# A vision tower on one core: the background products by groups of 32 weight columns, in pieces of two token tiles

**Trace summary.** How to read it: one execution, slowest core, us unless ns; L and a number is a source line. 1 busy time by engine, 2 the same in 40 slices (tenths; PEclk the granted TensorE clock), 3 DMA queues, 4 the chain that set the end, 5 groups by cost and what they waited for, 6 DMA issues and landing times.

```text
span 5231.6 us, 213261 instructions
## 1 busy us (share of the span) xinstructions
PE 5018.2 (96%) x85252; PEld 2396.9 (46%) x85252; DVE 1419.4 (27%) x3211; ACT 4576.1 (87%) x4826; POOL 355.3 (7%) x1608
## 2 busy tenths in 40 slices
PE   3799999999999999999999999999999999999994
PEld 2344444444444444444444444444444444444442
DVE  7204101253113521135211441114411153000325
ACT  0799999999899998999989999899989999899991
POOL 0000000000000000000000000000000000000000
PEclk7899999999999999999999999999999999999996
DMA  2312211231221321222221321222221231211212
GB/s 89 69 29 49 54 31 29 43 104 22 43 43 29 104 36 29 43 64 69 36 53 19 99 48 22 55 42 73 54 41 31 43 102 18 44 31 31 54 20 66
DMA packets 109546, 256.23 MB, mean 49 GB/s; under 512 B 18254, under 2 KB 78105, under 8 KB 104985
## 3 DMA queue, kind: packets, MB, share of 16 engines
q1 hardware_dynamic: 108720, 243.58, 20.7%
HBM read 139.34 MB, written 104.17 MB: 47 GB/s over the span
## 4 chain that ended last, share of the span: by engine, by line
PE 94%; DVE 3%; issue 1%; ACT 1%; DMA 1%; SPq 0%; ACTq 0%; POOL 0%; POOLq 0%; DVEq 0%
PE S L880 43%; PE PO L895 43%; PE S L809 2%; PE S L797 1%; PE S L802 1%; PE S L847 1%; PE S L826 1%; PE S L800 1%; PE S L833 1%; ACT E L480 0%; DVE DX L659 0%; DVE XN L554 0%; DVE QB L610 0%; DVE QSH L617 0%; DVE RF L623 0%
## 5 line engine op out<-in xcount | busy, mean ns | idle before, releaser
L480 ACT ACTIVATE E<-S 128x1024 f32<-128x1024 f32 (+1 forms) x4800 | 4569.4, 1068 | 543.7 <-PE S L880 541.8
L880 PE MATMUL S<-QA,KA 98*32 98x512 bf16 (+1 forms) x44352 | 3025.4, 357 | 62.7 <-DMA QA<-shift_scratch 33.3
L895 PE MATMUL PO<-E,VST 128*32 128x256 f32 (+1 forms) x38400 | 3069.6, 387 | 1.1 <-ACT E L480 0.3
L880 PEld LDWEIGHTS S<-QA,KA 98*32 98x32 bf16 x44352 | 922.9, 96 | 1604.5 <-ACT E L480 1226.4
L895 PEld LDWEIGHTS PO<-E,VST 128*32 128x32 f32 x38400 | 1150.0, 110 | 793.9 <-issue 76.7
L448 POOL COPY VST<-VH 128x16 f32 (+1 forms) x1600 | 352.1, 220 | 4768.9 <-PE PO L895 4613.3
L718 DVE COPY OB<-PO 128x512 f32<-128x512 f32 x64 | 44.3, 692 | 952.5 <-PE PO L895 952.5
L610 DVE TENSOR_SCALAR QB<-S,BQK 128x448 f32<-128x448 f32 (+1 forms) x112 | 76.7, 685 | 443.6 <-PE S L809 443.2
L809 PE MATMUL S<-XNT,WQK 128*128 128x224 f32 x448 | 149.9, 425 | 40.3 <-DVE QB L610 39.8
L659 DVE RECIPROCAL DX<-DX 128x3138 f32<-128x3138 f32 x8 | 158.1, 19767 | 19.0 <-DMA DX<-o_scratch 15.3
L571 DVE COPY H<-S 128x512 f32<-128x512 f32 (+1 forms) x56 | 35.5, 634 | 451.6 <-PE S L797 451.1
(11 more groups left out here) (82 smaller groups left out, 1276.9 us busy)
## 6 DMA issues: line engine op xcount, KB each, us to landing
qk_scratch<-PARTS SPq DMA_DIRECT2D x48, 784.5 KB, 5.6
QA<-qk_scratch SPq DMA_DIRECT2D x384, 98.1 KB
KA<-qk_scratch SPq DMA_DIRECT2D x384, 98.1 KB
o_scratch<-OB SPq DMA_DIRECT2D x64, 392.5 KB, 3.2
h_scratch<-H SPq DMA_DIRECT2D x8, 1600.0 KB, 5.7
v_scratch<-VRES SPq DMA_DIRECT2D x8, 1600.0 KB, 5.5
VH<-v_scratch SPq DMA_DIRECT2D x64, 200.0 KB, 6.2
H<-h_scratch SPq DMA_DIRECT2D x8, 1600.0 KB, 8.8
```

Source lines behind the costliest of these rows:

```text
L480: nc.scalar.activation(E[u][0:rows, 0:n * w].rearrange("p (n w) -> p n w", w=w), S[(par + ktp + u) % 2][0:rows, 0:n, 0:w], ACT.Exp, scale= ...
L880: last = nc.tensor.matmul(S[(par + kt + u) % 2][c:e, j, 0:w], KA[par][:, kt * P + c:kt * P + e], QA[par][:, q0 + j * w:q0 + (j + 1) * w], ...
L895: last = nc.tensor.matmul(PO[bank][32 * j:32 * j + 32, at:at + pw], VST[(par + kt) % 2][0:r, :], E[u][0:r, j * pw:(j + 1) * pw], start=kt ...
```

**Starting point.**

| what | before |
|---|---|
| time, median of 3 runs | 5228.55 us (5225.11 to 5229.68) |
| the profiled execution | 5233.42 us, its span 5231.6 us |
| TensorE matmul (PE) busy | 5018.2 us, 96% |
| TensorE weight load (PEld) busy | 2396.9 us, 46% |
| ScalarE (ACT) busy | 4576.1 us, 87% |
| VectorE (DVE) busy | 1419.4 us, 27% |
| the chain that ended last | PE 94%, DVE 3% |
| mean granted clock | 0.978 |

**Computes.**

```python
h = patches(x) @ W.T + b                   # 8 images, 56 x 56 patches of 48 values, 128 channels
h = concat(cls_tok, cls, h)                # N = 3138 tokens per image
qkv = layernorm(h) @ Wqkv.T + bqkv         # 8 heads of 16 channels
q, k = rope(q), rope(k)
attn = softmax(q @ k.T * 16 ** -0.5) @ v   # per image and head: 3138 x 3138
h = h + attn @ Wproj.T + bproj
y = layernorm(h)
s = softmax(mean(y, tokens) @ Wg + bg); e = argmax(s)      # one of 16 experts per image
h = h + s[e] * (y @ We[e] + be[e])
```

**Change tried.** A piece now has two token tiles instead of four, so a stage has 13 pieces instead of 7 (`NG`), and they are spread over nearly all steps of a head. Each product of a piece is split into four matmuls of 32 weight columns by `by_quads`, transposes too, which become plain float32 matmuls with the identity as moving operand. The embedding's 51 contracted rows are padded with zero rows to 65; the zero rows come from memory sets at the start and, for later images, by a load of their own (`zero_scratch`). The attention's division, formerly one reciprocal and one multiplication over 3138 columns, goes in 13 pieces, the first two ahead of the projection and piece g + 2 behind projection g; the projection waits for its own piece.

```diff
-GROUPS = [(g, min(4, NT - 4 * g)) for g in range(-(-NT // 4))]
+TG = 2
+GROUPS = [(g, min(TG, NT - TG * g)) for g in range(-(-NT // TG))]
...
-CW = 448
-NC = N // CW
-CHUNKS = [(c * CW, CW if c < NC - 1 else N - CW * (NC - 1)) for c in range(NC)]
-CMAX = CHUNKS[-1][1]
+CMAX = TG * P
+CHUNKS = [(c * CMAX, min(CMAX, N - c * CMAX)) for c in range(NG)]
+
+KE = 65
...
-A_AT = {h: dict(zip((2, 5, 8, 11, 14, 17, 20), range(NG * h, NG * h + NG))) for h in range(5)}
-C_AT = {5: dict(zip((10, 12, 14, 16, 18, 20, 22), range(0, NG))),
-        6: dict(zip((2, 5, 8, 11, 14, 17, 20, 22), range(NG, 2 * NG + 1))),
-        7: dict(zip((3, 7, 9, 12, 14, 17, 20, 22), range(2 * NG + 1, NCP)))}
+EARLY = (1, 2, 4, 5, 7, 8, 10, 11, 13, 14, 16, 18, 20)
+SPREAD = (1, 3, 5, 7, 9, 10, 12, 14, 16, 18, 20, 21, 23)
+A_AT = {h: dict(zip(EARLY if h == 0 else SPREAD, range(NG * h, NG * h + NG))) for h in range(5)}
+C_AT = {5: dict(zip((2, 3, 5, 6, 8, 9, 11, 12, 14, 15, 17, 18, 20), range(0, NG))),
+        6: dict(zip(EARLY + (22,), range(NG, 2 * NG + 1))),
+        7: dict(zip((3, 5, 6, 8, 9, 11, 12, 14, 15, 17, 18, 20, 21, 23), range(2 * NG + 1, NCP)))}
...
+            nc.gpsimd.memset(DX[0:KE, :], 0.0).then_inc(rows_ready, 1)
...
-            def attention_job(turn):
-
-                dve.wait_ge(den_in, OLOADS * 16 * (turn + 1))
-                cc.link(nc.vector.reciprocal(DEN[:], DEN[:]), turn)
-                dve.wait_ge(num_in, OLOADS * 16 * (turn + 1))
-                nc.vector.tensor_tensor(NUM[:], NUM[:], DEN[:], ALU.mult).then_inc(attn_ready, 1)
-                dve.wait_ge(h_in, 16 * turn + 16)
-                cc.link(nc.vector.tensor_tensor(H[:], H[:], BP[:, None, :].to_broadcast([P, NT, C]), ALU.add), turn, apart=True)
+            def attention_job(turn, g):
+
+                s, w = CHUNKS[g]
+                t, n = TG * g, GROUPS[g][1]
+                if g == 0:
+                    dve.wait_ge(den_in, OLOADS * 16 * (turn + 1))
+                cc.link(nc.vector.reciprocal(DEN[:, s:s + w], DEN[:, s:s + w]), turn)
+                if g == 0:
+                    dve.wait_ge(num_in, OLOADS * 16 * (turn + 1))
+                nc.vector.tensor_tensor(NUM[:, s:s + w], NUM[:, s:s + w], DEN[:, s:s + w],
+                                        ALU.mult).then_inc(attn_ready, 1)
+                if g == 0:
+                    dve.wait_ge(h_in, 16 * turn + 16)
+                cc.link(nc.vector.tensor_tensor(H[:, t:t + n, :], H[:, t:t + n, :],
+                                                BP[:, None, :].to_broadcast([P, n, C]), ALU.add), turn, apart=g < 2)
...
+                    if g < NG - 2:
+                        attention_job(turn, g + 2)
...
+            def by_quads(bank, at, weights, moving):
+
+                m, w = weights.shape[-1], moving.shape[-1]
+                for c in range(0, m, QUAD):
+                    e = min(c + QUAD, m)
+                    last = nc.tensor.matmul(bank[c:e, at:at + w], weights[:, c:e], moving, start=True, stop=True)
+                return last
+
...
-                            last = nc.tensor.matmul(bank[0:r, at:at + C], XS[:, t * P:t * P + r], WE[:],
-                                                    start=True, stop=True)
+                            last = by_quads(bank, at, XS[:, t * P:t * P + r], WE[:])
...
-                            last = nc.tensor.transpose(bank[:, at:at + r], XN[0:r, t, :], ident[0:r, 0:r])
+                            last = by_quads(bank, at, XN[0:r, t, :], ident[0:r, 0:r])
...
-                    last = nc.tensor.matmul(bank[:, x:y], WQK[:, side, :], XNT[:, s + x:s + y], start=True, stop=True)
+                    last = by_quads(bank, x, WQK[:, side, :], XNT[:, s + x:s + y])
...
-                    if first and g == 0:
-                        pe.wait_ge(attn_ready, turn + 1)
+                    if first:
+                        pe.wait_ge(attn_ready, NG * turn + g + 1)
```

More of the change, by code:

```diff
@@ L74 @@
 AGG_STEPS = 16
-C_STEPS = AGG_STEPS + 2 + 1 + NG + 2 + 2
+C_STEPS = AGG_STEPS + 2 * NG + 1 + NG + 2 + 2
 MPI = HEADS * NT * NMAX
@@ L116, in vit_tower @@
     o_s = dram("o_scratch", (GH, P, OW))
+    zero_s = dram("zero_scratch", (KE - 3 - FEAT, N))
     shift_s = dram("shift_scratch", (GH, SHIFT_ROWS, NSH), BF16)
@@ L133, in sem @@
             return ctx.enter_context(nc.semaphore(name))
-        WE = sb("WE", [3 + FEAT, C])
+        WE = sb("WE", [KE, C])
         WQK = sb("WQK", [C, 2, C])
@@ L160, in vit_tower @@
         DX = sb("DX", [C, N])
-        XS, DEN = DX[0:3 + FEAT, :], DX
+        XS, DEN = DX[0:KE, :], DX
         H = sb("H", [P, NT, C])
@@ L216, in vit_tower @@
         zeros_ready = sem("zeros_ready")
+        rows_ready = sem("rows_ready")
+        zeros_stored = sem("zeros_stored")
         shift_zeroed = sem("shift_zeroed")
@@ L266, in _ @@
             for s, v in ((scores, 1), (used, 4), (v_staged, 1), (o_out[0], 1), (o_out[1], 1), (o_stored[0], 16),
-                         (o_stored[1], 16), (attn_ready, 1), (out_stored, 64), (m_reduced, 1), (m_stored, 32),
+                         (o_stored[1], 16), (attn_ready, NG), (out_stored, 64), (m_reduced, 1), (m_stored, 32),
                          (den_in, OLOADS * 16), (num_in, OLOADS * 16), (h_in, 16), (c_issued, NCP),
@@ L276, in load_pixels, with load_zero_rows @@
                 sp.dma_start(XS[3:3 + FEAT, :], io["pixels"][a]).then_inc(pixels_in, 16)
+            def load_zero_rows():
+                sp.dma_start(XS[3 + FEAT:KE, :], zero_s[:]).then_inc(pixels_in, 16)
+            sp.wait_ge(rows_ready, 2)
             load_pixels(0)
-            for dst, src, arrived in ((WE[:], io["w_embed"], early_in), (WROW[:], io["w_row"], early_in),
+            sp.sem_inc(pixels_in, 16)
+            for dst, src, arrived in ((WE[0:3 + FEAT, :], io["w_embed"], early_in), (WROW[:], io["w_row"], early_in),
                              (BQK[:], io["b_qk"], early_in), (HSUM[:], io["head_sum"], early_in),
@@ L293, in _ @@
                          KQM[:, 0:GH * SHIFT_ROWS * NSH // P]).then_inc(shift_zeroed, 16)
+            sp.dma_start(zero_s[:], XS[3 + FEAT:KE, :]).then_inc(zeros_stored, 16)
             sp.wait_ge(bound_step, 10)
@@ L383, in _ @@
             sp.wait_ge(shift_zeroed, 16)
+            sp.wait_ge(zeros_stored, 16)
             load_head(0, 0, 0)
@@ L423, in _ @@
                         with sp.If(b < B - 2):
-                            sp.wait_ge(attn_ready, b + 1)
+                            sp.wait_ge(attn_ready, NG * b + NG)
                             load_pixels(following(b, 2))
+                            load_zero_rows()
                         with sp.If(b > 0):
@@ L526, in statistics @@
             def statistics(src, g, n):
-                for t in range(4 * g, 4 * g + n):
+                for t in range(TG * g, TG * g + n):
                     r = rows_of(t)
@@ L551, in normalise @@
             def normalise(src, g, ready):
-                for t in range(4 * g, 4 * g + GROUPS[g][1]):
+                for t in range(TG * g, TG * g + GROUPS[g][1]):
                     r = rows_of(t)
@@ L570, in before_job @@
                     dve.wait_ge(a_issued, NA * a + i + 1)
-                    nc.vector.tensor_copy(H[0:r, 4 * g:4 * g + n, :], groups(bank, n)[0:r]).then_inc(a_drained, 1)
+                    nc.vector.tensor_copy(H[0:r, TG * g:TG * g + n, :], groups(bank, n)[0:r]).then_inc(a_drained, 1)
                     dve.wait_ge(a_drained, NA * a + i + 1)
@@ L580, in before_job @@
                     dve.wait_ge(a_issued, NA * a + i + 1)
-                    nc.vector.tensor_copy(XNT[:, 4 * g * P:4 * g * P + w], bank[:, 0:w]).then_inc(a_drained, 1)
+                    nc.vector.tensor_copy(XNT[:, TG * g * P:TG * g * P + w], bank[:, 0:w]).then_inc(a_drained, 1)
                     if g < NG - 1:
@@ L595, in before_job @@
                     bias = BV[0:r, :].rearrange("p (h d) -> p h d", d=HD)[:, None]
-                    nc.vector.tensor_tensor(V[0:r, :, 4 * g:4 * g + n, :].rearrange("p h t d -> p t h d"),
+                    nc.vector.tensor_tensor(V[0:r, :, TG * g:TG * g + n, :].rearrange("p h t d -> p t h d"),
                                             bank[0:r, 0:n * C].rearrange("p (t h d) -> p t h d", h=HEADS, d=HD),
@@ L678, in after_job @@
                 if kind == "project":
-                    nc.vector.tensor_tensor(H1[0:r, 4 * g:4 * g + n, :], groups(bank, n)[0:r],
-                                            H[0:r, 4 * g:4 * g + n, :], ALU.add).then_inc(c_drained, 1)
+                    nc.vector.tensor_tensor(H1[0:r, TG * g:TG * g + n, :], groups(bank, n)[0:r],
+                                            H[0:r, TG * g:TG * g + n, :], ALU.add).then_inc(c_drained, 1)
                     dve.wait_ge(c_drained, NCP * turn + i + 1)
                     last = statistics(H1, g, n)
+                    if g < NG - 2:
+                        attention_job(turn, g + 2)
                     if g == NG - 1:
@@ L688, in after_job @@
```

(43 more changed lines are left out.)

**After the run.** New time over old: 0.9772, so faster.

| what | before | after |
|---|---|---|
| time, median | 5229.11 us | 5108.6 us (5106.3 to 5112.02) |
| ratio | | 0.9772, interval 0.9755 to 0.9788 |
| span of the profiled execution | 5231.6 us | 5104.5 us |
| ahead of the loop (up to the last load of Q and K) | 157.3 us | 186.9 us |
| the loop (to the store of its last output) | 4972.9 us | 4786.1 us |

The changed kernel is 120 us faster. Its profiled span is 127 us shorter: the loop gains 187 us, and the stages that have nothing beside them lose 30 us ahead of it and 30 us behind it.

The account below looks back on a forecast made before the run. The loop was taken as bound by ScalarE's pace, with TensorE close behind. From 5228.55 us, less 203 in the loop, plus 16 in the prologue, tail even, came 5042, lowered to 5030 for better packing; 8 in 10 between 4955 and 5130.

Parts of the forecast that it names:

- two close limits: Inside the loop: ScalarE's pace of 2.83 us a step, and TensorE catching up at 2.64 us for a step's six groups.
- The slack of a step: In the loop, TensorE has about 0.19 us to spare per step; background work beyond it stretches the loop.
- A product by column groups: Background product on TensorE, split into eight records of 128 columns: expected 0.21 to 0.32 us, with no break around it.
- a dearer piece of two products: Background piece in the loop: about 0.52 us on TensorE, 0.33 us after the slack of 0.19 us.
- A full image: One image in the loop with both kinds of background pieces: 629 us before, expected to save 29 us.
- the pieces ahead of the attention (A): 65 background pieces an image in the loop: expected to cost 21 us an image instead of 41.
- those behind it (C): 39 background pieces an image in the loop: expected to cost 13 us an image instead of 22.
- that rest: An image in the loop without pieces A and C: 566 us, taken as ScalarE's pace.
- The prologue: Ahead of the loop, VectorE alone on the chain: 11 us for twelve more pieces of nine operations, plus some 5 us.
- The other stages: Prologue stages besides query and key: expected to add some 5 us.
- The tail: Behind the loop: taken as even, with shorter pieces but the division overlapped.
- The strongest way to slower: Short records cost 80 ns each, 178 products 114 us an image: 5460 us; chance of any slower result 0.05.

**Why the prediction's loop was right and its ends were too short.**

The main cause of the gain is the shape of the background products. Before, each half of a background piece put full-width products (128 weight columns) between attention products in groups of 32 columns. That cost TensorE 0.74 us for two products. With the new kernel's pieces kept at two tiles but full width, a half of one product cost 0.51 us, and in column groups it costs 0.22 us. So the products' own work is the same 0.22 to 0.23 us in either form, and about 0.29 us a half was a break around the full-width ones (0.25 us around transposes). Full width with everything else changed took 5462.8 us; column groups with pieces of four tiles in the old steps took 5106.8 us; the whole change took 5108.6 us, and the kernel before 5229.1 us. With the transposes alone back at full width the time was 5140.2 us. The column groups thus carry all of the gain, and the finer pieces net nothing. The Trainium skill's page "TensorEngine Tiling (Array Packing)", section "Key Properties", says that changing the tiling mode, and not just the tile, drains the engine. The traces agree: there is such a break, about 0.29 us per half for the way into the other shape and back. What part of this is the drain proper and what part a wide weight load that nothing hides, was not separated.

Point by point:

- That the loop has two close limits, ScalarE's pace and TensorE's, held: with TensorE time taken out of the background steps, ScalarE's waits for scores fell from 541.8 to 273.9 us (without the one wait ahead of the loop, from 397.5 to 101.8), and in a stretch with background ScalarE is now busy 238 of 240 us, where it was 221. The slack of a step was put a little too high: the six groups of a step take 2.67 us and not 2.64, which leaves 0.16 us instead of 0.19.
- A product by column groups was put at 0.21 to 0.32 us without a break around it; it takes 0.22 us. The sum had assumed a dearer piece of two products, 0.52 us instead of 0.44.
- A full image was put at 29 us less and is 27 us less (629.6 to 602.2). The difference to the image without them prices the pieces: the pieces ahead of the attention (A) now cost 602.2 - 579 = 23 us an image (put at 21), those behind it (C) 602.2 - 592 = 10 us (put at 13); before they cost 41 and 23. What is left is 569 us, against an assumed 566. The prediction called that rest ScalarE's pace although it had ScalarE's exponentials at 571 us an image, so 566 was a little low. The loop as a whole gained 187 us where 203 were predicted; the next point more than covers the missing 16 us.
- The stall was not foreseen: early in head 6 of images 0 to 5 TensorE stood still for 2 to 4.4 us and waited for nothing that the profile shows. In those six images the pixels for a later image are loaded there; images 6 and 7 load none and show no stall, and image 6 takes 598.6 us against a mean of 602.7 for images 1 to 5. Issuing the pixels' load a head later took the stall away and the time to 5078.4 us, 30 us less: there full images take 598.4 us, and the loop gains 214 us. Leaving out only the zero rows' load took 12 us off. With full-width products and all these loads in place no such stall shows, and with only the transposes at full width, which are head 6's background, TensorE waits there at most 1.6 us, for ScalarE. So it takes both the load and the form with many short instructions. But these need not run: image 0's head 6 has no background, since there is no image before it, and its stall is the longest. What it shares with the others is the program, which holds eight matmuls instead of one for each transpose and branches over them there. That points to instructions arriving late, which is inferred. The trace fits it: a DMA queue that carries instructions moves a packet every 6 to 8 us ahead of the stall in image 2, then one at 1837 us and the next only at 1847 us, with the DMA engines 99% busy between them, and TensorE goes on at 1850.3.
- The prologue (image 0's pieces A, ahead of the loop) was put at 16 us more and is 30 us more, and both terms of that sum were too small. The fixed cost of a VectorE operation was put at 0.1 us, 11 us for twelve more query and key pieces. Such a piece takes 5.41 us at 448 columns and 3.80 us at 256, by the starts of its first operation. A straight line through these has 1.65 us of fixed cost for nine operations, 0.18 us each; twelve more pieces make 20 us of it. The other stages were put at 5 us. The transposes' stage alone, whose VectorE and TensorE steps follow one another, takes 27.3 us from its first operation to the first value product (34.45 to 61.76) instead of 18.5 (33.76 to 52.29), another 9.
- The tail (image 7's pieces C, behind the loop) was taken as even, and that step failed: it is 30 us longer. The division was said to be overlapped. Divided by pieces, VectorE waits behind its first short reciprocal, 8.8 us for the load of the numerators and 3.2 us for the load of H, and its second reciprocal starts 30.3 us after the loop's end; before, the long reciprocal started after 15.1 us and hid both loads. With the last image's division in one piece the tail is 17 us shorter and the kernel takes 5096.4 us. The transposes and the routing, from the statistics' end to the expert's bias, take 37 us instead of 28, with twice the number of pieces as in the prologue.
- The strongest way to slower, that short records cost 80 ns each, did not come: eight take 0.22 us, 27 ns each. The 80 ns came from busy time over count: a group of eight records of 256 columns is busy for about 0.62 us, but the next group starts 0.44 us after it, so busy time over count counts stretches twice. It also counted 178 products an image; with query and key pieces of 256 columns there are 202, which would have made this rival slower still.

The forecast of 5030 us was 79 us too low: by the spans 16 us in the loop, 14 us in the prologue and 30 us in the tail, and another 12 us that had been taken off the sum of 5042 for packing nearer to an ideal end, with no row behind it; the 7 us left are the difference between medians and profiled spans. That the loop came within 16 us of its gain is in part luck: a cheaper piece than assumed and the stall pull in opposite directions.

**What to carry to other kernels.**

When a side job shares TensorE with a stream in column groups, try the same column groups for its products. Read the cost of a side job from start to start of the groups around it, less what they take without it, and compare one product with two to split work from break. A finer division of the work gained 33 us here where the engine that drains it was off the critical path and lost 35 us in the stages with nothing beside them, so such stages should keep the large pieces. A short operation in place of a long one can also uncover a load that the long one hid. When an engine stands still and nothing in the profile releases it, look at which loads were issued just before: moving one of them was worth 30 us here.

**What the runs showed of the hardware that was not expected.**

- A transpose at full width with one record costs TensorE 0.36 us in this stream, more than the same transpose as a float32 product in eight records of 32 weight columns (0.22 us). A second one beside it adds only 0.11 us.
- In the prologue the value stage's column groups took 4.70 us for 88 records (0.43 us a product) where the granted clock reads 1.00, twice the 0.22 us of the loop at 1.00. In the loop 0.43 us goes with a reading of 0.50 (1389.1): behind an idle time of 4.4 us TensorE worked at half rate from 1384.8 to about 1390. Two transposes in column groups also take the same 1.11 to 1.12 us in the prologue at a reading of 1.00 as in the tail at 0.50. The reading of the first 60 us should not be trusted alone; the starts of the records tell the rate.
- After each of the seven image boundaries the clock reads the lower of its two levels, 1.2 of 2.4 GHz, for some us, and so it does after four of the six stalls; after the stalls at 1245.6 us (2.9 us long) and 3658.5 us (2.3 us) it reads 1.00. A stall can thus cost more than its own length: 3.5 us of idle time was followed by mean readings of 0.66 and 0.73 over 5.6 us. Images 1 to 5 are 4.1 us longer than image 6, and their stalls are 2.8 us on average.
